# Spectral convolution block: spectrum plane loads issued by GpSimd instead of SyncE, and group square sums through one constant stationary matrix

**Trace summary.** How to read it: one execution, slowest core, us unless ns; L and a number is a source line. 1 busy time by engine, 2 the same in 40 slices (tenths; PEclk the granted TensorE clock), 3 DMA queues, 4 the chain that set the end, 5 groups by cost and what they waited for, 6 DMA issues and landing times.

```text
span 3047.9 us, 74692 instructions
## 1 busy us (share of the span) xinstructions
PE 2391.2 (78%) x31616; PEld 2309.4 (76%) x31616; DVE 1623.3 (53%) x2389; ACT 1105.3 (36%) x1249; POOL 323.2 (11%) x1273
## 2 busy tenths in 40 slices
PE   7999999999999655444545445456998998988989
PEld 7999999999999655444545445455997887977978
DVE  5555555555554244344443344444776765756757
ACT  2444444444444343233332233332332322322323
POOL 2333332332322100000000000000000000000000
PEclk9999999999999877766767666678999999999999
DMA  7667766677668988766788767886999999999998
GB/s 200 188 188 229 214 186 194 192 231 206 195 186 220 223 273 284 277 232 240 279 279 284 267 224 250 284 285 228 352 373 361 366 333 339 378 324 341 364 342 313
DMA packets 387051, 817.29 MB, mean 268 GB/s; under 512 B 9648, under 2 KB 140720, under 8 KB 370480
## 3 DMA queue, kind: packets, MB, share of 16 engines
q1 hardware_dynamic: 316032, 673.65, 67.6%
q10 hardware_dynamic: 66064, 70.29, 7.5%
q0 software_dynamic: 4608, 68.16, 5.3%
HBM read 541.53 MB, written 270.53 MB: 266 GB/s over the span
## 4 chain that ended last, share of the span: by engine, by line
PE 67%; DMA 18%; issue 7%; DVE 6%; ACT 1%; SPq 0%; ACTq 0%; POOL 0%; DVEq 0%; POOLq 0%
PE ps L953 16%; PE ps L863 15%; PE ps L876 15%; DMA arena<-f_spectrum 13%; PE ps L965 12%; PE ps L928 6%; DMA g_spectrum<-arena 4%; DVE small L579 3%; DVE arena L617 2%; DVE arena L603 1%; PE ps L890 1%; PE ps L892 1%; ACT arena L808 1%; PE ps L891 0%; DMA f_spectrum<-wring 0%
## 5 line engine op out<-in xcount | busy, mean ns | idle before, releaser
L928 PE MATMUL ps<-arena,wring 128*64 128x64 f32 x8320 | 504.9, 296 | 528.7 <-DVE arena L617 452.2
L928 PEld LDWEIGHTS ps<-arena,wring 128*64 128x64 f32 x8320 | 498.3, 215 | 535.4 <-DVE arena L617 401.6
L953 PE MATMUL ps<-tab,wring 128*64 128x128 f32 x8192 | 516.6, 280 | 94.8 <-issue 70.4
L953 PEld LDWEIGHTS ps<-tab,wring 128*64 128x64 f32 x8192 | 451.8, 139 | 124.1 <-issue 98.3
L863 PE MATMUL ps<-tab,wring 128*128 128x128 f32 x4096 | 539.3, 278 | 5.6 <-ACT wring L723 3.7
L842 ACT ACTIVATE arena<-ps,small 128x1024 f16<-128x1024 f32 x256 | 285.3, 1114 | 680.4 <-PE ps L953 680.4
L876 PE MATMUL ps<-tab,wring 128*128 128x130 f32 x4096 | 523.3, 276 | 0.2 <-DVE wring L554 0.2
L678 DVE SCALAR_TENSOR_TENSOR arena<-ps,small,arena 128x1024 f16<-128x1024 f32 x256 | 328.7, 1284 | 324.8 <-ACT arena L842 324.8
L863 PEld LDWEIGHTS ps<-tab,wring 128*128 128x128 f32 x4096 | 496.5, 193 | 5.9 <-issue 5.9
L876 PEld LDWEIGHTS ps<-tab,wring 128*128 128x128 f32 x4096 | 491.0, 192 | 0.4 <-ACT wring L723 0.3
L554 DVE COPY wring<-ps 128x512 f32<-128x512 f32 x256 | 177.1, 692 | 470.8 <-PE ps L863 470.8
(11 more groups left out here) (37 smaller groups left out, 568.8 us busy)
## 6 DMA issues: line engine op xcount, KB each, us to landing
wring<-in_x_dram SPq DMA_DIRECT2D x128, 1024.0 KB, 14.8
out_dram<-wring SPq DMA_DIRECT2D x63, 2048.0 KB, 16.0
g_spectrum<-arena POOLq DMA_DIRECT2D x32, 2080.0 KB, 13.1
wring<-L_conv_weights_real_dram SPq DMA_DIRECT2D x15, 4160.0 KB, 44.9
wring<-L_conv_weights_imag_dram ACTq DMA_DIRECT2D x15, 4160.0 KB, 42.1
arena<-f_spectrum SPq DMA_DIRECT2D x30, 2080.0 KB, 16.7
wring<-g_spectrum SPq DMA_DIRECT2D x120, 520.0 KB, 12.8
f_spectrum<-arena SPq DMA_DIRECT2D x16, 2080.0 KB, 15.7
```

The source lines that it names most:

```text
L928: ins = nc.tensor.matmul(ps_g[(m * GPQ + n) % 4][CO * k:CO * k + CO, y - n * GK], w_sb[:, m // 2, :, (2 * s + k) * KY + y], planes[:, s::2 ...
L953: ins = nc.tensor.matmul(ps_v[n % 2][KH * r:KH * r + KH, b, :, o], g3[:, s, o, n * CB + b, r:r + KH], table.rearrange("p (h m) -> p h m", ...
```

**Starting point.**

| what | value |
|---|---|
| time, median of 3 | 3046.38 us (3046.31 to 3047.44) |
| profiled execution, its own time | 3049.62 us |
| span of that execution | 3047.9 us |
| granted TensorE clock, whole span | 0.882 |
| 0 to 1000 us: PE busy, VectorE busy, GpSimd busy, clock, DMA share | 973.52, 539.19, 301.08 us, 0.99, 0.70 |
| 1140 to 2060 us: PE busy, VectorE busy, GpSimd busy, clock, DMA share | 451.51, 394.79, 15.41 us, 0.70, 0.76 |
| 2060 to 3048 us: PE busy, VectorE busy, clock, DMA share | 882.93, 640.48 us, 0.95, 0.95 |

**Task.**

```python
def _gn(v, G=32, eps=1e-5):
    g = v.reshape(B_, G, C_ // G, H_, W_)
    m = jnp.mean(g, axis=(2, 3, 4), keepdims=True)
    s = jnp.var(g, axis=(2, 3, 4), keepdims=True)
    return ((g - m) / jnp.sqrt(s + eps)).reshape(v.shape)

x_freq = jnp.fft.rfft2(_gn(x), norm='ortho')
x_seg = x_freq[:, :, :n_heads * mpx, :].reshape(Bn, C, n_heads, mpx, freq_W)
out_top = jnp.einsum('bihxy,hioxy->bohxy', x_seg, w)     # w complex, n_heads = 4, mpx = 16
out_freq = pad(out_top)
x = x + jnp.fft.irfft2(out_freq, s=(128, 128), norm='ortho') + bias
```

**Patch.** In the forward stage, the sum of squares within rows was brought to every partition by four matmuls for each pair of units, each with a 128-column stationary matrix (`row_m2` or `row_dd`, spread over 128 columns by GpSimd) and one moving column. Now GpSimd adds both terms into one small tile of 16 columns (`row_q`), and one matmul with a constant stationary matrix `ones` multiplies it; VectorE picks each partition's own group with a mask and a reduction, one more instruction and one more wait.

In the mixing stage, the loads of planes leave SyncE's queue. GpSimd issues them, each just before the store of the same turn's result, which GpSimd has issued all along. The weights stay where they were. The first planes, loaded in pieces ahead of the stage by SyncE and ScalarE, get a semaphore of their own.

```diff
             def mix_turn(i, m, head, x0, last):          # SyncE
 
-                if not (last and m > 1):
+                if m % 2 and not (last and m > 1):
                     sp.wait_ge(mix_done, (i * BODY2 + m + 1) * GPQ)
-                    load_planes(*((i, m + 2) if m < 2 else (i + 1, m - 2)))
                 if m % 2 and not last:
                     load_w(head, x0 + m // 2 * WK, m // 2)
...
         def _(pool):
...
                 tt(row_diff, me, mo, ALU.subtract).then_inc(rows_step, 1)
+                tt(row_m2, m2e, m2o, ALU.add)
                 tt(row_sum, spread(me), spread(mo), ALU.add)
-                tt(row_m2, spread(m2e), spread(m2o), ALU.add)
                 pool.wait_ge(rows_step, q * ROWS_STEPS + 1)
-                tt(row_dd, spread(row_diff), spread(row_diff), ALU.mult).then_inc(rows_step, 1)
+                tt(row_q, row_diff, row_diff, ALU.mult).then_inc(rows_step, 1)
+                pool.wait_ge(rows_step, q * ROWS_STEPS + 2)
+                tt(row_diff, row_q, row_const, ALU.mult).then_inc(rows_step, 1)
+                pool.wait_ge(rows_step, q * ROWS_STEPS + 3)
+                tt(row_q, row_m2, row_diff, ALU.add).then_inc(rows_step, 1)
...
+            def load_planes(q, m):
+
+                src = f_dram[bass.ds(q, 1), :, :, 2 * m:2 * m + 2].rearrange("q r c k g m -> (q r c) (k g m)")
+                pool.dma_start(planes[:, m % 2].rearrange("p k g y b -> p (k g y b)"), src).then_inc(pl_loaded[m % 2], 16)
+
+            def next_planes(i, m):
+
+                pool.wait_ge(mix_done, (i * BODY2 + m + 1) * GPQ)
+                load_planes(*((i, m + 2) if m < 2 else (i + 1, m - 2)))
...
             for m in range(BODY2):
+                next_planes(0, m)
                 store_g(0, m)
-            with pool.Fori(1, ITER2) as i:
+            with pool.Fori(1, ITER2 - 1) as i:
                 for m in range(BODY2):
+                    next_planes(i, m)
                     store_g(i, m)
...
         def _(dve):
...
-                nc.vector.tensor_scalar(inner, ps_q, EPS, None, ALU.add).then_inc(s_read, 1)
+                nc.vector.tensor_tensor(inner_of, ps_q, own_group.unsqueeze(1).to_broadcast([P, 2, 8]), ALU.mult)\
+                    .then_inc(q_read, 1)
+                dve.wait_ge(q_read, q + 1)
+                nc.vector.tensor_reduce(inner, inner_of, mybir.AxisListType.X, ALU.add).then_inc(s_read, 1)
...
         def _(pe):
...
                 for e in range(2):
-                    nc.tensor.matmul(ps_s[:, e], spread(row_sum[:, e]), ident, start=True, stop=True)
-                    nc.tensor.matmul(ps_q[:, e:e + 1], spread(row_m2[:, e]), ones_col, start=True, stop=False)
-                    ins = nc.tensor.matmul(ps_q[:, e:e + 1], spread(row_dd[:, e]), diff_col, start=False, stop=True)
+                    nc.tensor.matmul(ps_s[:, e], row_sum[:, e].rearrange("p g n -> p (g n)"), ident,
+                                     start=True, stop=True)
+                ins = nc.tensor.matmul(ps_q.rearrange("p e g -> p (e g)"), ones,
+                                       row_q.rearrange("p e g -> p (e g)"), start=True, stop=True)
                 ins.then_inc(s_done, 1)
```

More of the change, by code:

```diff
@@ L92, in spectral_conv_kernel @@
         views = []
-        for n in (P, NC, NC, P, P, P, P, 1, 1, 2):
+        for n in (P, NC, NC, P, P, P, P, P, 8, 2):
             views.append(tab[:, at:at + n])
             at += n
-        dft_h, dft_wr, dft_wi, ident, inv_r, inv_i, inv_w, ones_col, diff_col, dc_mask = views
+        dft_h, dft_wr, dft_wi, ident, inv_r, inv_i, inv_w, ones, own_group, dc_mask = views
         wring = ctx.enter_context(nc.sbuf_tensor("wring", [P, 2 * CO * WK * KY], fp32))
@@ L117, in spectral_conv_kernel @@
                 for t in (arena[:, PLANE:2 * PLANE], wring[:, 2 * WT - PLANE:2 * WT])]
-        stat = ctx.enter_context(nc.sbuf_tensor("stat", [P, 1080], fp32))
+        stat = ctx.enter_context(nc.sbuf_tensor("stat", [P, 620], fp32))
         at = 0
         cols = []
-        for n in (2 * 2 * 8 * 6, 16, 256, 256, 256, 12, 2, 2, 2, 2, 2, 2, 2, 2, 2, 2, 16, 16, 8):
+        for n in (2 * 2 * 8 * 6, 16, 256, 16, 16, 12, 16, 2, 2, 2, 2, 2, 2, 2, 2, 2, 16, 16, 32, 2):
             cols.append(stat[:, at:at + n])
@@ L126, in spectral_conv_kernel @@
         st = cols[0].rearrange("p (s e g v) -> p s e g v", s=2, e=2, g=8)
-        row_diff = cols[1].rearrange("p (e g) -> p e g", e=2)
-        row_sum, row_m2, row_dd = (t.rearrange("p (e g n) -> p e g n", e=2, g=8) for t in cols[2:5])
+        row_sum = cols[2].rearrange("p (e g n) -> p e g n", e=2, g=8)
+        row_diff, row_m2, row_q = (cols[n].rearrange("p (e g) -> p e g", e=2) for n in (1, 3, 4))
+        inner_of = cols[6].rearrange("p (e g) -> p e g", e=2)
         sp_st = cols[5].rearrange("p (e v) -> p e v", e=2)
-        inner, var, sd, rs0, ms, d2, f2, ta, tb, tc = cols[6:16]
+        var, sd, rs0, ms, d2, f2, ta, tb, tc = cols[7:16]
         rstd, dc = cols[16:18]
-        consts = cols[18].rearrange("p (n m) -> p n m", n=4)
+        consts = cols[18][:, 0:10].rearrange("p (n m) -> p n m", n=5)
+        row_const = cols[18][:, 16:32].rearrange("p (e g) -> p e g", e=2)
+        inner = cols[19]
         planes = arena[:, 0:3 * PLANE // 2].rearrange("p (s k g y b) -> p s k g y b", s=3, k=2, g=BG, y=KY)
@@ L146, in spectral_conv_kernel @@
         ps_s = ps[:, 7, 0:2 * P].rearrange("p (e h) -> p e h", e=2)
-        ps_q = ps[:, 7, 2 * P:2 * P + 2]
+        ps_q = ps[:, 7, 2 * P:2 * P + 16].rearrange("p (e g) -> p e g", e=2)
         ps_g = [ps[:, 2 * s:2 * s + 2, :].rearrange("p a (y n) -> p (a y) n", n=2 * B) for s in range(4)]
@@ L162, in spectral_conv_kernel @@
         s_read = sem("s_read")
+        q_read = sem("q_read")
         var_step = sem("var_step")
@@ L178, in spectral_conv_kernel @@
         pl_loaded = [sem(f"pl_loaded{s}") for s in range(2)]
+        first_loaded = sem("first_loaded")
         pl_dve = sem("pl_dve")
@@ L210, in spectral_conv_kernel @@
         PAIRS = UNITS // 2
-        ROWS_STEPS, VAR_STEPS, ROOT_STEPS, RSTD_STEP = 2, 5, 7, 5
+        ROWS_STEPS, VAR_STEPS, ROOT_STEPS, RSTD_STEP = 4, 5, 7, 5
         def unit(i, j):
@@ L299, in load_x3 @@
                     sp.dma_start(x3[:, j, b:b + step], rows(x, i, j, b, b + step)).then_inc(x3_loaded[j], 16)
-            def load_planes(q, m):
-                src = f_dram[bass.ds(q, 1), :, :, 2 * m:2 * m + 2].rearrange("q r c k g m -> (q r c) (k g m)")
-                sp.dma_start(planes[:, m % 2].rearrange("p k g y b -> p (k g y b)"), src).then_inc(pl_loaded[m % 2], 16)
             def load_first(c, g):
                 src = f_dram[0, 0, c, 0:KG, g].rearrange("c k g m -> c k (g m)")
-                sp.dma_start(first_planes[c, :, g].rearrange("p k g m -> p k (g m)"), src).then_inc(pl_loaded[0], 16)
+                sp.dma_start(first_planes[c, :, g].rearrange("p k g m -> p k (g m)"), src).then_inc(first_loaded, 16)
             def load_g3(i, s, k=slice(0, KX)):
@@ L407, in _ @@
         def _(pool):
[L408 to L411, removed]
+            PER_512, PER_16, HALF, THREE_HALVES, EPSILON = range(5)
+            for n, value in enumerate((1.0 / 512, 1.0 / 16, -0.5, 1.5, EPS)):
+                nc.gpsimd.memset(consts[:, n], value)
+            nc.gpsimd.memset(row_const[:, :, :], float(W // 2)).then_inc(consts_ready, 1)
             pool.wait_ge(consts_ready, 1)
@@ L446, in variance @@
                 pool.wait_ge(var_step, q * VAR_STEPS + 2)
-                tt(tc, ta, consts[:, PER_16], ALU.mult).then_inc(var_step, 1)
+                tt(tc, ta, consts[:, PER_16], ALU.mult)
+                tt(d2, inner, consts[:, EPSILON], ALU.add).then_inc(var_step, 1)
                 pool.wait_ge(var_step, q * VAR_STEPS + 3)
@@ L450, in variance @@
                 pool.wait_ge(var_step, q * VAR_STEPS + 4)
-                tt(var, ta, inner, ALU.add).then_inc(var_step, 1)
+                tt(var, ta, d2, ALU.add).then_inc(var_step, 1)
             def scales(i, j):
@@ L506, in _ @@
             for m in range(BODY2):
+                next_planes(0, m)
                 store_g(0, m)
-            with pool.Fori(1, ITER2) as i:
+            with pool.Fori(1, ITER2 - 1) as i:
                 for m in range(BODY2):
+                    next_planes(i, m)
                     store_g(i, m)
+            for m in range(BODY2):
+                if m < 2:
+                    next_planes(ITER2 - 1, m)
+                store_g(ITER2 - 1, m)
             pool.wait_ge(own_max_ready, 2)
@@ L583, in _ @@
             nc.vector.memset(w_run, 0.0).then_inc(w_run_ready, 1)
+            dve.wait_ge(tab_loaded, 16)
             steps_of(dve, step)
@@ L590, in wait_planes @@
             def wait_planes(i, m):
-                if isinstance(i, int) and i == 0 and m == 1:
-                    dve.wait_ge(pl_loaded[0], FIRST_PARTS)
+                if isinstance(i, int) and i == 0 and m < 2:
+                    dve.wait_ge(first_loaded, FIRST_PARTS)
```

(24 more changed lines are left out.)

**Estimate beforehand.** TensorE was taken to bound the forward stage, and alternating plane loads and building/mixing the mixing stage. 3046 - 45 (forward) - 130 (mixing) = 2871 us, last stage unchanged; range 2800 to 2965.

**Outcome.** Faster: a run takes 6.4% less time than it did.

The changed kernel takes 2851.18 us (median of 4 runs, 2844.0 to 2855.07) beside 3046.35 us before: a ratio of 0.9358 with a 95% interval of 0.9338 to 0.9378, 195 us less.

A forecast was written before the change was run, and what follows sets the result against it.

The forecast's parts named there:

- Forward stage, 45 us less forecast: Forward stage, TensorE: 84 us of one-column matmuls go, 33 us come; 51 us less, counted as 45 for longer GpSimd/VectorE chain.
- Mixing stage, 130 us less forecast: Mixing stage: two turns fall from 65.8 to 56 us; 8.5 us counted for each of 15 double turns, 130 us.
- the step that placed the long load: Mixing stage before: the 24.8 us load follows an odd turn, runs while both weight loads do, shares SyncE's queue with one.
- the new landing time, 13 us: Mixing stage: plane loads through GpSimd's queue take 13 us, like its same-size store, 13.1 us in the median.
- the store behind the load would take part of the gain back: Mixing stage: result store lands some 13 + 13 us after the turn began, delaying the last group's copy; 8.5 us gain counted.
- The last stage is unchanged.: Last stage, after the mixing: the change brings no gain or loss there.
- The way to a slower kernel: Mixing stage: serial load and store, 15 us each, make two turns 72 us, adding 95 us; 3096 us total; slower: 0.08.

**Why the prediction was right, and where it was not.**

It was that the kernel would take 2871 us, with 2800 to 2965 as range; it takes 2851. The main cause of the gain is that the loads of planes (the rows of the spectrum that a turn of the mixing stage works on) left a queue in which they stood behind weights. With that move alone the kernel took 2909.7 us beside 3045.7 before, 136 of the 195 us, and a load of planes landed in 12.3 us in the median where it was 16.7, with the long ones of 24 us gone.

- Forward stage, 45 us less forecast, from four one-column matmuls fewer and one 16-column matmul more for each pair. The size was right: with the sums alone changed the stage ended 43 us earlier (1084.8 to 1041.8 us). Its working, 84 us gone and at most 33 us new, holds two errors that nearly cancelled, which is luck: the new matmul shows 19.2 us and not 33, and the 84 us of the old ones overlap other work, so that TensorE's busy time in the stage fell by 47 us where the rows of these matmuls and of the untouched one beside them fell by 81.
- Mixing stage, 130 us less forecast, 140 measured. The size was right, but the step that placed the long load failed: it said that the 24.8 us load follows an odd turn and is slow because it shares the engines and the queue with weights issued at the same time. In the trace of before the load after an odd turn is issued just ahead of the weights and lands in 11.5 us; the long one follows an even turn and waits behind 4,160 KB of real weights issued 26 us earlier in its own queue; in a load of 24.8 us the first transfer starts 16.3 us after the issue. Issuing those weights in two halves, so that less stands ahead, brought 84 of the 140 us with the planes still on SyncE's queue (2962.3 us). The forecast held in spite of it because it took the new landing time, 13 us, from a transfer of the same size already on GpSimd's queue; the loads land there in 12.0 us in the median. That is partly luck: the prediction held that weights streaming beside the load slow it down, and they stream beside it on GpSimd's queue as well.
- That the store behind the load would take part of the gain back. Right in kind: the store is now in the chain of most turns, with 16 to 18 us. In size it was too dark: load and store were put at 13 + 13 us one after the other, and the store lands about 19 to 20 us after the turn's end, as it is issued 1.8 us after the load and takes up to 17.8. Two turns take 55.3 us (2 x 27.7). The way to a slower kernel, 15 us for each in series and 36 us for a turn, didn't come about: the large transfers of load and store push the weights aside, to some 20 to 30 GB/s for each of their queues, and the weights have two turns of time to land. The two took 13.1 to 14.5 us together from the first transfer to the last, not 15 us each.
- "The last stage is unchanged." Wrong: it is 24 us shorter, with the sums alone changed 17 us. With 20 idle matmuls put in front of it in the kernel before, and nothing else, it became 39.5 us shorter (972.5 to 933.0 us), so where the loop's code begins sets most of it: one of two pauses of 4 to 7 us at the start of each round goes, in which TensorE waits for nothing that the profile shows. That they are waits for code is inferred, from six 16 KB instruction packets fewer in seven rounds. In the changed kernel the second pause is shorter and not gone: these idle times fell from 70.4 to 42.5 us. A longer table in memory left it at 972.9 us, and the moved loads alone at 973.8.

What stays open is the other 56 us of the mixing's gain. The traces show two differences, and no run isolates them. With the real weights in halves, a load of 18.2 us on SyncE's queue started its first transfer 6.2 us after the issue, beside imaginary weights streaming on the other queue, and its own transfers took 10.8 us, taking turns with the store's; on GpSimd's queue these are mostly 3.8 to 5.0 and 6.5 to 7.7 us, the store coming behind. Why a load that is next in its queue waits 6.2 us beside a stream is open too; without one it waits 1.0 us. A run that gave the planes SyncE's queue for themselves, with both weights on ScalarE's, showed the same 6 us, and loads of 15 to 18 us where they had been 24. It took 3052.3 us, but there the imaginary weights landed after 74 us and ScalarE was held 21 to 24 us by issuing them, so its time doesn't decide.

**What to carry to other kernels.**

A latency-critical load must not be issued behind a bulk load in the same queue: look for a load whose time to landing alternates, and read in the timeline what was issued ahead of it in its queue, one turn earlier too. Moving it to another queue costs nothing in bytes, but what is issued next in that queue (here the store of the single result buffer) becomes the next link of the chain. And when a stage that the change doesn't touch moves, compare the pauses at the start of its loop before looking for a cause in data: a few instructions more or less ahead of a long loop moved this kernel by 35 us.

**What the runs showed of the hardware that was not expected.**

- Queues share the DMA engines nearly by transfers, not by bytes: 383 GB/s for a queue with rows of 16,640 bytes beside 26 and 27 for two with rows of 1,040 bytes. Once it moves, a load with large rows hardly notices a stream with small ones beside it.
- It notices it before: on SyncE's queue a load of planes started its first transfer 1.0 us after the issue with nothing streaming, and 5.9 to 6.6 us after it beside weights on the other queue; on GpSimd's queue it was mostly 3.8 to 5.0 us beside two streams.
- One queue with rows of 1,040 bytes reached about 190 GB/s, two together 2 x 177.
- Two loads of 4,160 KB issued back to back by ScalarE held it for 25 us or more (0.55 + 24.39 us, and 12.53 + 21.34 in another turn); SyncE's issue of planes behind weights took up to 9.5 us, where one ahead of the weights takes 0.33.
- The Trainium skill, "DMA: Bandwidth & Descriptors", section "Issuing engines are not separate DMA queues", has it that issuing from several engines saves only the issuing time. The measurement decides: with the same bytes and the same 16 engines, moving one load to another issuer took 136 us off, and shortening what stood ahead of it in its own queue took 84 us off.
- Twenty matmuls more made the kernel 35 us faster, through the place of TensorE's loop in its code.
